# Eight-core attention and FFN layer: shared first projections, other homes for x tiles, a later turn of the context, results on ScalarE's queue

### What does this kernel compute?

```python
def attn(x):                                   # per sequence, 16 heads
    q = rmsnorm(x @ w_dq, g_q) @ w_uq          # 2048 -> 768 -> 16 * (128 + 64)
    q_nope, q_pe = split(q)
    kv = rmsnorm(x @ w_dkv, g_kv)              # 2048 -> 512
    k_nope, v = kv @ w_uk, kv @ w_uv
    k_pe = x @ w_kr                            # 2048 -> 64, shared by the heads
    q_pe, k_pe = rope(q_pe), rope(k_pe)
    scores = causal((q_nope @ k_nope.T + q_pe @ k_pe.T) * 192 ** -0.5)
    return (softmax(scores) @ v) @ w_o

def ffn(x):                                    # weights are int32 codes
    g = silu((x @ (wq_gate - 128).T) * s_gate)
    u = (x @ (wq_up - 128).T) * s_up
    return ((g * u) @ (wq_down - 128).T) * s_down

x = x + attn(layernorm(x))
y = x + ffn(layernorm(x))
```

### What does the change do?

- Opening: tiles 0 and 1 are turned first and projected together, each quarter of the kv weights serving both. The kv results take turns in three PSUM banks instead of two, and the rotary key of even tiles below 8 goes to other columns of its bank. VectorE finishes the trigonometric tables before the statistics of tile 2, and takes each tile's copy ahead of the next tile's shift. The loads of tiles 10 and 11 go to slots 2 and 3, those of 12 and 13 follow two tiles earlier than before. The loads of the query weights and the value weights wait for other tiles.
- Attention: the first slot's context is turned at step 19 of the head, instead of 16.
- Output projection: the normalised rows are written in two halves, and the turn starts with the first; from the second tile on VectorE makes a tile's FFN operands in one function that reads the lower half from PSUM, and the turn comes two blocks earlier.
- Ending: ScalarE's DMA queue loads the residual in eight slots, eight blocks ahead, and stores the results; GpSimd did both in four slots. The last block is scaled and stored in two halves.

```diff
--- before.py
+++ after.py
@@ -48,7 +48,7 @@
 KEY_STEPS = (2, 7, 12, 17)
 NORM_STEPS = (20, 21, 22, 23)
 BOUND_STEP = 8
-TURN_STEPS = (16, 30)
+TURN_STEPS = (19, 30)
 ROOT_BITS = float(0x1FBD1DF5)
 
 C_HI = 6.28125
@@ -234,7 +234,7 @@
     m.act = [at("act%d" % i, [128, NQ], BF16, 2 * i if i < 32 else 136 + 2 * (i - 32)) for i in range(NH)]
     m.ring = [at("ring%d" % i, [128, 1024], BF16, 80 + 2 * i) for i in range(RING)]
     m.sdbc = at("sdbc", [128, DM], F32, 128)
-    m.x1r = [at("x1r%d" % i, [128, 512], F32, 104 + 2 * i) for i in range(4)]
+    m.x1r = [at("x1r%d" % i, [128, 512], F32, 104 + 2 * i if i < 4 else 112 + 2 * i) for i in range(8)]
     m.y1 = [at("y1%d" % i, [128, 512], F32, 112 + 2 * i) for i in range(4)]
 
     m.ps_h = ps("ps_h", [128, 16, 128], BF16)
@@ -306,12 +306,18 @@
 
 def x_slot(n):
 
-    return n % 4 if n < 8 else 4 + n % 2
+    return n % 4 if n < 8 or n in (10, 11) else 4 + n % 2
 
 
 def kv_bank(m, n):
 
-    return m.ps_v[0] if n < 8 and n % 2 else m.ps_kv
+    return (m.ps_kv, m.ps_v[0], m.ps_v[1])[n % 3] if n < 8 else m.ps_kv
+
+
+def key_part(m, n):
+
+    c0 = 0 if n < 8 and n % 2 == 0 else QL
+    return m.ps_cq[:, c0:c0 + RD]
 
 
 def turned_count(s, n):
@@ -412,10 +418,12 @@
     for n in range(2, NT):
         if n == 3:
             e.wait_ge(*s.wkvr_in[2].at("kvr"))
-        elif 4 <= n < 8:
+        elif 4 <= n < 8 or 10 <= n < 14:
             e.wait_ge(*s.act.at("h", n - 4))
-        elif n >= 10:
+        elif n >= 14:
             e.wait_ge(*s.act.at("h", n - 2))
+        if n == 4:
+            e.wait_ge(*s.wkvr_in[3].at("kvr"))
         rows(n)
         if n == 5:
             for out_t, in_t in ((m.second[:, :], d.second), (m.gq[:, :], d.g_q_b),
@@ -442,9 +450,9 @@
         e.dma_start(out=m.wkvr[:, 4 * i:4 * i + 4, :], in_=d.w_kvr[:, 4 * i:4 * i + 4, :]).then_inc(*s.wkvr_in[i].dma("kvr"))
 
     for i in range(4):
-        e.wait_ge(*s.pe.at("kv", i + 1 + i // 2))
+        e.wait_ge(*s.pe.at("kv", i + 2))
         e.dma_start(out=m.wcq[:, 4 * i:4 * i + 4, :], in_=d.w_cq[:, 4 * i:4 * i + 4, :]).then_inc(*s.wcq_in[i].dma("cq"))
-    e.wait_ge(*s.pe.at("kv", 7))
+    e.wait_ge(*s.pe.at("kv", 8))
     e.dma_start(out=m.wuv[:, :, :], in_=d.w_uv).then_inc(*s.wuv_in.dma("uv"))
 
     e.wait_ge(*s.pe.at("projected", NT - 1))
@@ -469,7 +477,7 @@
 
     e.wait_ge(*s.pe.at("q pe", 7))
     key_weights(0)
-    e.wait_ge(*s.act.at("h", 7))
+    e.wait_ge(*s.act.at("h", 11))
     e.wait_ge(*s.dve.at("mask"))
     e.memset(m.v[:, :, :, VD:VD + 1], 1.0).then_inc(*pool.up("column of ones"))
     e.wait_ge(*s.pe.at("q", 2 * H - 1))
@@ -518,23 +526,36 @@
             if c in (7, 15):
                 i.then_inc(*pe.up("turned", n, c // 8))
 
+    def project_first():
+
+        for c in range(16):
+            if c % 4 == 0:
+                t.wait_ge(*s.wkvr_in[c // 4].at("kvr"))
+            for n in range(2):
+                if c == 0:
+                    t.wait_ge(*s.dve.at("hT", n))
+                    t.wait_ge(*s.act.at("hT", n))
+                i = t.matmul(kv_bank(m, n)[:, :], m.hT[n][:, c, :], m.wkvr[:, c, 0:KVL], start=(c == 0), stop=(c == 15))
+                if c == 15:
+                    i.then_inc(*pe.up("kv", n))
+
     def project_kv(n):
 
         t.wait_ge(*s.dve.at("hT", n))
         t.wait_ge(*s.act.at("hT", n))
-        if n >= 2:
-            t.wait_ge(*s.dve.at("kv", n - 2 if n < 9 else n - 1))
+        if n >= 3:
+            t.wait_ge(*s.dve.at("kv", n - 3 if n < 8 else 6 if n == 8 else n - 1))
         for c in range(16):
-            if n == 0 and c % 4 == 0:
-                t.wait_ge(*s.wkvr_in[c // 4].at("kvr"))
             i = t.matmul(kv_bank(m, n)[:, :], m.hT[n % 2][:, c, :], m.wkvr[:, c, 0:KVL], start=(c == 0), stop=(c == 15))
         i.then_inc(*pe.up("kv", n))
 
     def project_rest(n):
 
         hT = m.hT[n % 2]
-        if n:
+        if n >= 8:
             t.wait_ge(*s.dve.at("k rotated", n - 1))
+        elif n >= 2:
+            t.wait_ge(*s.dve.at("k rotated", n - 2))
         if n >= 8:
             if n > 8:
                 t.wait_ge(*s.dve.at("cq", n - 1))
@@ -544,7 +565,7 @@
                 t.matmul(m.ps_cq[:, 0:512], hT[:, c, :], m.wcq[:, c, 0:512], start=(c == 0), stop=(c == 15))
                 t.matmul(m.ps_cq[:, 512:QL], hT[:, c, :], m.wcq[:, c, 512:QL], start=(c == 0), stop=(c == 15))
         for c in range(16):
-            i = t.matmul(m.ps_cq[:, QL:QL + RD], hT[:, c, :], m.wkvr[:, c, KVL:KVL + RD], start=(c == 0), stop=(c == 15))
+            i = t.matmul(key_part(m, n), hT[:, c, :], m.wkvr[:, c, KVL:KVL + RD], start=(c == 0), stop=(c == 15))
         i.then_inc(*pe.up("projected", n))
 
     def turn_kv(n):
@@ -582,17 +603,20 @@
             i.then_inc(*pe.up("v", n))
 
     turn(0)
-    for n in range(8):
+    turn(1)
+    project_first()
+    project_rest(0)
+    turn(2)
+    project_rest(1)
+    for n in range(2, 8):
+        project_kv(n)
         turn(n + 1)
-        project_kv(n)
         project_rest(n)
-        if n:
-            turn_kv(n - 1)
+        turn_kv(n - 2)
     for n in range(8, NT):
         if n + 1 < NT:
             turn(n + 1)
-        if n > 8:
-            turn_kv(n - 1)
+        turn_kv(n - 1 if n > 8 else 6)
         project_kv(n)
         if n == 8:
             turn_kv(n - 1)
@@ -855,7 +879,7 @@
         v.wait_ge(*(s.act.at("cq dev", n) if n >= 8 else s.pe.at("projected", n)))
         if n == 0:
             v.wait_ge(*dve.at("cos"))
-        kr = m.ps_cq[:, QL:QL + RD].rearrange("p (two f) -> p two f", two=2)
+        kr = key_part(m, n).rearrange("p (two f) -> p two f", two=2)
         v.tensor_tensor(m.ra[:, 0:2, :], kr, m.cos[:, n, :].unsqueeze(1).to_broadcast([128, 2, 32]), ALU.mult).then_inc(*dve.up("k cos", n))
         v.tensor_tensor(m.ra[:, 2:4, :], kr, m.sin[:, n, :].unsqueeze(1).to_broadcast([128, 2, 32]), ALU.mult).then_inc(*dve.up("k sin", n))
         after()
@@ -888,7 +912,6 @@
     stats(1)
     shift(1)
     turned_left(0)
-    stats(2)
     v.wait_ge(*s.act.at("trig"))
     v.tensor_mul(m.tk[:, :, :], m.tk[:, :, :], m.t2[:, :, :]).then_inc(*dve.up("half sine"))
     after()
@@ -901,17 +924,24 @@
     after()
     v.tensor_scalar(m.sin[:, :, :], m.t1[:, :, :], 2.0, None, ALU.mult).then_inc(*dve.up("sin"))
     v.tensor_scalar(m.cos[:, :, :], m.t2[:, :, :], -2.0, 1.0, ALU.mult, ALU.add).then_inc(*dve.up("cos"))
-    for n in range(8):
+    turned_left(1)
+    stats(2)
+    shift(2)
+    stats(3)
+    turned_left(2)
+    shift(3)
+    v.wait_ge(*s.gkv_in.at("g kv"))
+    kv_rows(0)
+    rotate_key(0)
+    stats(4)
+    for n in range(2, 8):
+        turned_left(n + 1)
         shift(n + 2)
-        turned_left(n + 1)
-        if n == 1:
-            v.wait_ge(*s.gkv_in.at("g kv"))
-        if n:
-            kv_rows(n - 1)
-            rotate_key(n - 1)
+        kv_rows(n - 1)
+        rotate_key(n - 1)
         if n + 3 < 10:
             stats(n + 3)
-        if n == 1:
+        if n == 2:
             v.tensor_scalar(m.mask[0:64, 64:128], m.mdif[0:64, :], 0.0, None, ALU.is_ge).then_inc(*dve.up("mask own"))
         if n == 7:
             v.wait_ge(*s.small.at("constants"))
@@ -1152,18 +1182,25 @@
     deviation(1)
     turned_right(0)
     normalise(1)
-    for n in range(8):
+    turned_right(1)
+    deviation(2)
+    normalise(2)
+    kv_root(0)
+    turned_right(2)
+    deviation(3)
+    normalise(3)
+    kv_root(1)
+    for n in range(2, 8):
         deviation(n + 2)
-        if n >= 2:
-            kv_columns(copy, a, m, s, act, n - 2)
         turned_right(n + 1)
         normalise(n + 2)
         kv_root(n)
-    kv_columns(copy, a, m, s, act, 6)
+        kv_columns(copy, a, m, s, act, n - 2)
     for n in range(8, NT):
         if n + 1 < NT:
             turned_right(n + 1)
         if n == 8:
+            kv_columns(copy, a, m, s, act, 6)
             kv_columns(copy, a, m, s, act, 7)
         if n + 2 < NT:
             deviation(n + 2)
@@ -1302,22 +1339,6 @@
     e.wait_ge(*s.x1_out[1].at(7))
     e.wait_ge(*s.pe.at("m", NM - 1, M7))
     e.dma_start(out=m.sdbc[:, :], in_=d.s_down_b).then_inc(*s.s_down_in.dma("s_down"))
-    for ds in range(4):
-        for tt in range(8):
-            i = ds * 8 + tt
-            b = i % 4
-            if i >= 4:
-                e.wait_ge(*s.dve.at("y", i - 4))
-                e.dma_start(out=d.y_out[((i - 4) % 8) * 128:((i - 4) % 8 + 1) * 128, (i - 4) // 8 * 512:((i - 4) // 8 + 1) * 512],
-                            in_=m.y1[b][:, :]).then_inc(*s.y_out[b].dma(i - 4))
-            e.dma_start(out=m.x1r[b][:, :],
-                        in_=d.x1_scr[tt * 128:(tt + 1) * 128, ds * 512:(ds + 1) * 512]).then_inc(*s.x1_in[b].dma(i))
-    for i in range(28, 32):
-        b = i % 4
-        e.wait_ge(*s.dve.at("y", i))
-        e.dma_start(out=d.y_out[(i % 8) * 128:(i % 8 + 1) * 128, 1536:2048], in_=m.y1[b][:, :]).then_inc(*s.y_out[b].dma(i))
-    for i in range(28, 32):
-        e.wait_ge(*s.y_out[i % 4].at(i))
 
 
```

(89 more changed lines are left out.)

### What does the profiler show before the change?

One profiled execution on the slowest core, in us unless ns is written; L12 is line 12 of the kernel. 1 busy time (PEld: TensorE's weight loads), 2 busy tenths in 40 slices (PEclk: granted clock), 3 DMA queues, 4 the chain that ended last, 5 costly groups with the idle time before them and its releaser, 6 DMA issues.

```text
span 1599.0 us, 27518 instructions; the slowest of 8 cores (1590.5 to 1599.0 us)
## 1 busy us (share of the span) xinstructions
PE 1498.4 (94%) x8591; PEld 753.3 (47%) x8756; DVE 881.1 (55%) x1612; ACT 637.2 (40%) x1008; POOL 176.7 (11%) x387
## 2 busy tenths in 40 slices
PE   3989999998999999998999999999999999999995
PEld 1545544455555555444444444444444444444442
DVE  6754447555555551556767667767767734242412
ACT  3744326555555553224554554464455400000000
POOL 0000003123333332000000000000000001020201
PEclk9999999999999999999999999999999999999998
DMA  9961051002121125544666656656656697767643
GB/s 223 223 133 53 1 89 31 15 14 41 28 42 28 28 34 127 185 165 143 167 177 175 176 170 177 180 164 181 183 159 177 175 275 201 241 178 231 181 131 79
DMA packets 54012, 215.14 MB, mean 135 GB/s; under 512 B 7408, under 2 KB 7408, under 8 KB 49136
## 3 DMA queue, kind: packets, MB, share of 16 engines
q1 hardware_dynamic: 42848, 164.34, 35.2%
q0 software_dynamic: 11024, 49.03, 15.2%
HBM read 219.34 MB, written 16.78 MB: 148 GB/s over the span
## 4 chain that ended last, share of the span: by engine, by line
PE 81%; DVE 8%; DMA 5%; issue 4%; ACT 1%; DVEq 0%; POOL 0%; SPq 0%; ACTq 0%; POOLq 0%
PE ps_m__58 L1397 4%; PE ps_m__59 L1397 4%; PE ps_m__56 L1397 4%; PE ps_m__54 L1397 4%; PE ps_m__57 L1397 4%; PE ps_m__55 L1397 4%; PE ps_m__60 L1397 4%; PE ps_m__61 L1397 4%; PE ps_f__45 L680 2%; PE ps_cx__41 L767 2%; PE ps_y__67 L1462 2%; PE ps_y__63 L1462 2%; PE ps_y__65 L1462 2%; PE ps_y__69 L1462 2%; DMA x<-x_oth 2%
## 5 line engine op out<-in xcount | busy, mean ns | idle before, releaser
L1489 DVE TENSOR_SCALAR ring<-stg 128x1024 bf16<-128x1024 int32 x88 | 59.9, 693 | 150.4 <-PE ps_y__65 L1462 74.1
L489 POOL TENSOR_TENSOR p<-p,mask__2 128x64 bf16<-128x64 bf16 (+1 forms) x256 | 96.2, 381 | 178.7 <-ACT p L1240 174.1
L1675 ACT ACTIVATE gate<-c,sgate_c__8 128x512 bf16<-128x512 f32 x88 | 63.3, 719 | 87.7 <-DVE c L1597 60.3
L1531 DVE TENSOR_TENSOR wc<-b,wc 128x1024 bf16<-128x1024 bf16 x132 | 90.5, 685 | 7.7 <-ACT b L1666 4.9
L1666 ACT ACTIVATE b<-stg 128x1024 bf16<-128x1024 int32 x88 | 92.0, 1045 | 0.9 <-DVE wc L1531 0.9
L1666 ACT ACTIVATE wc<-stg 128x1024 bf16<-128x1024 int32 x88 | 92.1, 1046 | 0.0
L767 PE MATMUL ps_cx__41<-v,p 128*128 128x129 bf16 x832 | 89.3, 220 | 0.5 <-POOL p L489 0.3
L767 PEld LDWEIGHTS ps_cx__41<-v,p 128*128 128x128 bf16 x832 | 64.2, 98 | 33.4 <-issue 2.5
L1240 ACT ACTIVATE p<-ps_s__42 128x512 bf16<-128x512 f32 (+3 forms) x128 | 61.7, 482 | 40.8 <-PE ps_s__42 L736 24.9
L1397 PE MATMUL ps_m__58<-xc,wc 128*128 128x512 bf16 x307 | 74.8, 385 | 2.4 <-DVE xc L1511 2.2
L1397 PE MATMUL ps_m__57<-xc,wc 128*128 128x512 bf16 x307 | 74.4, 379 | 0.7
(11 more groups left out here) (371 smaller groups left out, 3012.6 us busy)
## 6 DMA issues: line engine op xcount, KB each, us to landing
stg<-wg SPq DMA_DIRECT2D x88, 512.0 KB, 6.7
stg<-wu SPq DMA_DIRECT2D x88, 512.0 KB, 6.1
stg<-wd SPq DMA_DIRECT2D x88, 512.0 KB, 5.8
x<-x_oth SPq DMA_DIRECT2D x8, 1024.0 KB, 11.1
x<-x_own SPq DMA_DIRECT2D x8, 1024.0 KB, 10.4
wo_sb<-w_o POOLq DMA_DIRECT2D x16, 512.0 KB, 6.0
x1t<-x_own SPq DMA_DIRECT2D x8, 1024.0 KB, 6.4
x_scr<-x1t POOLq DMA_DIRECT2D x8, 1024.0 KB, 4.3
```

What stands on the lines that cost most here:

```text
L489: e.tensor_tensor(m.p[:, i % PRING, z0:a0 + 64], m.p[:, i % PRING, z0:a0 + 64], m.mask[:, 64 + z0 - a0:128], ALU.mult).then_inc(*pool.up(" ...
L1489: v.tensor_scalar(m.ring[j % RING][:, :], m.stg[n % STG][:, :], -128.0, None, ALU.add).then_inc(*dve.up("cast", n))
L1531: v.tensor_tensor(slot(m, i, r)[:, :], x[:, :], y[:, :], op).then_inc(*dve.up("mix", i, r))
L1675: a.activation(m.gate[:, b, ta * 512:(ta + 1) * 512], c[:, :], AF.Silu, scale=m.sgate_c[:, i + b:i + b + 1]).then_inc(*act.up("silu", i, w ...
```

### What were the times without the change?

| | |
|---|---|
| median of 3 runs | 1597.93 us (1595.77 to 1676.56) |
| the profiled execution's own time | 1600.57 us |
| its span on the slowest core (cores: 1590.5 to 1599.0) | 1599.0 us |
| TensorE matmul busy | 1498.4 us (94%) |
| VectorE / ScalarE / GpSimd busy | 881.1 / 637.2 / 176.7 us |
| chain that ended last | PE 81%, DVE 8%, DMA 5%, issue 4%, ACT 1% |
| DMA busy, tenths, in the first five slices of 40 us | 9 9 6 1 0 |
| granted TensorE clock | 0.987 to 0.991 on all cores |

### What was predicted before the run?

The prediction took TensorE, busy for 94% of the span, to bound the kernel. Its terms, 12 (opening) + 19 (attention) + 3 (output projection) + 9 (ending) = 43 us, gave 1555 us, with 1543 to 1575 in 8 cases of 10.

### Did it help?

Faster: a run takes 2.4% less time than it did.

| | before | after |
|---|---|---|
| median of the runs | 1597.93 us | 1559.99 us |
| ratio, with its 95% interval | | 0.9762 (0.9745 to 0.9778) |
| span of the profiled execution, slowest core | 1599.0 us | 1558.7 us |
| TensorE matmul busy | 1498.4 us (94%) | 1503.5 us (96%) |
| granted TensorE clock, mean of a core | 0.987 to 0.991 | 0.996 to 0.997 |

The changed kernel is 37.9 us faster by the medians. The two busy times of TensorE can't be compared: the trace before holds 8591 matmul records and the one after 8756. To place the gain, the first or last TensorE instruction of each stage was read from the trace of every core; the table has the medians of the eight cores. Each stretch is the difference of two neighbouring medians, the ending is the median of each core's own difference.

The account below looks back on a forecast made before the run.

Parts of the forecast that it names:

- The prediction's mechanism: Attention: 14 waits for VectorE's normalised context, 21.0 us, at most 2.0 us each, covered by three later steps; 19 us counted.
- The opening: Opening: freed load slots and joint first projections let tiles run ahead; 12 us counted of 31.6 us of TensorE waits.
- The bytes of the loads: Opening: DMA engines nine tenths busy in the first two slices, same bytes must land, so not all 31.6 us counted.
- The output projection: Around the last turn: split rows and the sum read from PSUM take most of 3.0 and 2.2 us waits; 3 us.
- The ending: After TensorE's last product: eight slots loaded ahead, no reload behind a store, so VectorE follows TensorE at once; 9 us.
- The rival: Opening loses 10 us to slowed weights, attention's waits return for exponentials, late stores cancel the ending; about 1605 us, no separate chance.

### Why was the prediction right, and where its terms were wrong?

**The main cause.** 24.1 of the 39.2 us come from the attention, and they come from moving one step number: with the turn of the first slot's context at step 19 in place of 16, and nothing else changed, the kernel took 1574.83 us, ratio 0.9857 (0.984 to 0.9875), and its attention 263.0 us where 287.3 us stood before. TensorE had waited at 14 turns, 21.0 us in all, for a context that VectorE had in its queue behind a string of small operations, the bound that it takes from another head's keys. The prediction's mechanism, a wait at most 2.0 us long that three steps of about 0.77 us cover, was right. Its size, 19 us, was low by 5. A head's period, between like rows of VectorE, fell from 18.5 to 16.8 us; 1.7 us each and 14 times that are 24 us, where a single wait showed 1.5 us. With the later turn alone TensorE's idle time in the attention fell by 20.8 us (24.5 to 3.7, medians of the cores), so the 2 us that the prediction left standing of the 21.0 went as well. Matmul time fell too, by 3.4 us (262.7 to 259.3), a term that the prediction doesn't have. By an estimate from the granted clock before, 0.61 and 0.54 in two stretches of 2 us behind the longest wait (rows in the last section), 1.7 us of these are the clock's.

**Why the step and not VectorE's order.** Moving the bound behind the context, with the turn left at step 16, took the wait at the turn from 21.0 to 3.8 us and left the time where it was, ratio 1.000 (0.9988 to 1.0011): TensorE then waited 14.4 us for keys that VectorE now made behind the bound. The later turn works since it asks for the context when VectorE has it anyhow, and pushes no other result back.

**The opening: the step that failed.** The prediction took 12 us out of 31.6 us of waits; the stage, up to the first product of the rotary queries, gave 4.9 by the two profiles, and 2.4 to 2.7 against four further profiles in which the stage was as before (233.2 to 233.5 us, where the first had 235.7). It joined two rows that don't belong together: the wait of 18.5 us for the normalised rows, which ends 18.5 us after the start, and the load of 21.6 us, issued at 79.95. TensorE's rows of the kernel before (start us, us, engine line operation, wait in brackets) show where the waits lie:

```profile
18.48 1.87 PE L517 MATMUL ps_h__26<-iden__0,h 128*128 128x128 bf16 x16 [18.48 <-ACT h L1113]
23.81 1.86 PE L517 MATMUL ps_h__26<-iden__0,h 128*128 128x128 bf16 x16 [3.46 <-ACT h L1113]
...
108.37 1.86 PE L517 MATMUL ps_h__26<-iden__0,h 128*128 128x128 bf16 x16 [4.73 <-ACT h L1113]
```

The 18.5 us are the time from the start of the program to the first tile; after the change, which alters the order of later tiles, they are 18.6 us. The wait that the slow load caused was 4.73 us, at tile 11 (1.1 to 4.9 us on the eight cores). Without the first wait, 8.2 us of waits for rows and 4.9 us at tile 2 were to be had, and the change brought 2 to 5 us. The waits at tiles 2 and 11 did go, but seven waits for ScalarE's half of the turned tiles, 5.2 us in all on the profiled core, came with the new order; before, none above 0.2 us was there. Behind the first wait TensorE's idle time in the opening so fell from 20.5 to 18.0 us only (medians of the cores). Matmul time fell from 196.2 to 193.2 us, with a mean granted clock between 20 and 230 us of 0.97 to 0.98 on the cores before and 0.98 to 1.00 after. The joint first projections did bring tiles forward: tile 7's key projection starts some 5.4 us earlier (73.5 for 78.9, medians of the cores), but tile 8's only 0.5 us (89.5 for 90.0). There TensorE's new order asks for tile 9's rows soon after tile 8's turn and waits 2.6 us for ScalarE, and on five of the eight cores the granted clock then falls: these start tile 8's key projection at 89.2 to 91.1 us, the other three at 88.1 to 88.4. Busy time between 80 and 90 us after the change (columns: stretch, length, busy us with instructions of PE, PEld, DVE, ACT, POOL, granted clock, DMA share, GB/s), of cores 5 and 6:

```profile
80.00:90.00 10.00, 10.00 (x47) 4.83 (x48) 5.18 (x14) 5.16 (x10) 0.53 (x1) 0.81 0.73 240
...
80.00:90.00 10.00, 9.63 (x81) 5.88 (x79) 4.24 (x11) 4.86 (x10) 0.53 (x1) 1.00 1.06 272
```

Before, all eight cores stood at 1.00 in this stretch. The bytes of the loads, which the prediction held to be the limit, were not seen to be one here: the wait is 2.6 to 2.7 us on all eight cores, though tile 9's rows landed anywhere between 64.5 and 70.5 us. With the kv projection of tile 8 and the turn of tile 6's kv rows put ahead of tile 9's turn, to keep the lead, the opening took 235.7 us, 5 us more, and TensorE waited for ScalarE (6.0 us) and VectorE (2.4 us); how much of the lead can be kept stays open. Putting the loads of tiles 10 to 13 back alone left the time at 1561.73 us, against 1559.99, and brought no wait at tile 11 back, so the new slots were hardly needed. What the traces show in their place is the value weights: with these 2 MB issued 0.6 us ahead of it the load of tile 11 took 17.3 to 21.9 us (40 cores of five profiles), with them 6.3 to 8.8 us behind it, from the same slot and at the same time, 4.9 to 6.6 us (8 cores). Whether their place alone frees tile 11, and how it shares the opening's gain with the joint first projections and VectorE's order, was not run.

**The output projection.** The prediction counted 3 us; the stretch gave 0.2, and the one behind it, which holds the last turn, 0.5. One wait of 3.0 us at the last turn did go, but the waits for the first and the second half of the rows (1.2 and 0.3 us there), 2.5 us in place of 2.2 for the operand of M1, one of the seven products, and 1.4 us at a product shortly behind it took its place. From the first FFN product to the start of M1's it took 9.6 us before and 8.9 after (profiled cores): the chain through the normalised rows was cut into other parts and hardly shortened.

**The ending: right size, wrong reason.** The prediction read 11 us between TensorE's last product and the last store, and put 9 us of it down to reads of the residual queued behind stores. The store was issued at 1587.8, and TensorE's last product of the kernel before ended at 1583.1, not 11 us ahead of the store, as its row shows:

```profile
1581.25 1.89 PE L1432 MATMUL ps_y__65<-ring,act 128*128 128x512 bf16 x8
```

So only 4.7 us lay ahead of the last store, and 11.2 us lay behind it. Of these, 2.3 us are the store's way to its landing and 8.63 us the DRAIN that closes GpSimd's program:

```profile
L1725 POOLq DRAIN  x1: 8631/8631/8631, 1590.2 to 1590.2; - x1
```

It starts when GpSimd's last store has landed, takes 8.63 us on each of the eight cores, and the span ends 0.2 us behind it. That is the main cause of the ending's gain: after the change ScalarE stores, GpSimd's DRAIN runs from 1251.0 to 1268.2, out of the way, and from the last landing to the end of the span it is 0.3 us in place of 8.9 (medians of the cores). From TensorE's last product to the last landing it was 5.7 us and is 4.1. With the reads moved eight blocks ahead on GpSimd's queue the ending fell from 14.5 to 13.4 us, all of it ahead of the last landing (4.5 us), with the DRAIN behind it as before. So of the 10.1 us some 8.6 are the DRAIN's, some 1.1 the reads', and what is left, 0.4 us, falls to the halves and the other queue together. With the late reads kept and only the last four stores given to ScalarE's queue the ending fell to 9.2 us and no further: there GpSimd's DRAIN (8.3 us), which starts behind an earlier store, still ends last on every core, 4.2 us behind the landing of the last store on the profiled one.

The Trainium skill, page "Trainium Kernel Development and Optimization", section "Key Constraints", says that queues of the three issuing engines use the same 16 DMA engines and that issuing from several "only saves the sequencer's issue time". By that rule moving four stores of about 0.55 us issue each could give, as an estimate, some 2 us at most; the run gave 5.3 us of ending. From TensorE's last product to the last landing it took 4.6 us in place of 5.7, which is within the estimate; the rest of the gain is GpSimd's DRAIN, which came earlier and of which the rule says nothing. The Trainium skill's page "DMA: Bandwidth & Descriptors", section "Issuing engine by pattern", calls the Sync and ScalarE path "generally faster"; the last stores of 256 KB don't show it: from issue to landing they took 2.4 us on ScalarE's queue after the change, and 2.3 us on GpSimd's with the reads moved ahead (medians; with the reads between the stores, before, 5.3 us).

In sum 12 + 19 + 3 + 9 was to be 43 us, and 4.9 + 24.1 + 0.7 + 10.1, less 0.6 in the queries, came between the two profiles: an opening 7 us short and an attention 5 us over nearly met. That the sum came so near is luck in part, and so is the ending's term. The rival, early loads that only slow the weights and waits for exponentials that replace those for the context, did not show: neither stands among the waits of TensorE with more than 1.2 us.

### What carries over to other kernels?

When one engine waits for a result that a second engine makes in program order, first look whether the reader can simply ask later: that cost one number here and gave 24 us, while moving the work that stood in front gave nothing, since the next result in the queue became late by as much. Before a total of waits goes into a sum, split it by when each wait falls: a wait of the first instruction is the start of the program, and the reordering of later work gave none of it back here (18.5 us before, 18.6 after). And measure an ending from the last product of the bounding engine, behind the last store's issue as well as ahead of it, and look for what closes each engine's program: here it was worth more than the reads.

### What did the runs show of the hardware?

GpSimd's program ends late. After its last store was issued, the span went on for 11.2 us in the kernel before, though the bytes had moved within about 2 us; the rows of its last stretches (columns: stretch, length, busy us with instructions of PE, PEld, DVE, ACT, POOL, granted clock, DMA share, GB/s) show nothing that counts as busy from 1590 on:

```profile
1588.00:1590.00 2.00, 0.00 (x0) 0.00 (x0) 0.00 (x0) 0.00 (x0) 0.37 (x1) 0.50 0.39 145
1590.00:1592.00 2.00, 0.00 (x0) 0.00 (x0) 0.00 (x0) 0.00 (x0) 0.00 (x0) 0.50 0.00 0
...
1596.00:1599.00 3.00, 0.00 (x0) 0.00 (x0) 0.00 (x0) 0.00 (x0) 0.00 (x0) 0.50 0.00 0
```

The time is that of the DRAIN with which GpSimd's program closes, which is not counted as busy: 8.63 us behind the landing of its last store on all 32 cores of the four profiles in which GpSimd stores last, 8.30 us where its last four stores were given to ScalarE. What the DRAIN does in this time no row tells. Where GpSimd had no store to wait for, after the change, it took 15.2 to 17.4 us in the middle of the program, and with all results on ScalarE's queue the span ended 2.3 us after VectorE's last add.

TensorE's clock fell once within the attention before, behind the longest of the waits (2.02 us, ending at 455.8):

```profile
454.00:456.00 2.00, 0.24 (x5) 0.27 (x6) 1.33 (x4) 0.49 (x1) 0.37 (x1) 1.00 0.63 91
456.00:458.00 2.00, 2.00 (x13) 0.98 (x11) 0.42 (x1) 0.38 (x1) 0.31 (x1) 0.61 0.04 8
458.00:460.00 2.00, 2.00 (x13) 1.34 (x12) 1.12 (x2) 0.36 (x1) 0.00 (x0) 0.54 0.00 0
460.00:462.00 2.00, 2.00 (x20) 1.27 (x18) 0.00 (x0) 1.31 (x4) 0.65 (x2) 1.00 0.00 0
```

After 0.24 us of work in 2 us the granted clock stood near 0.5, the lower of its two levels (1.2 of 2.4 GHz), for most of 4 us, and 13 instructions ran in each 2 us where 20 ran in the next. A wait so costs more than its length; over a whole core the mean granted clock rose from 0.987 to 0.991 before to 0.996 to 0.997 after.
